# Reordering the start and the side work of an edge loop in a graph layer on one core

### What is the reference?

```python
xn = _layernorm(x, axis=-1)
x = x + gnn(xn, src, dst, edge_weight, ...) + mix(xn, ...)
x = x + ffn(_layernorm(x, axis=-1), ...)

# gnn
gathered = edge_vals[:, None] * x[cols]
new_x = jax.ops.segment_sum(gathered, rows, num_segments=N_NODES)
out1 = new_x @ hamilton1
out1 = batch norm over the nodes, gamma, beta; tanh
return out1 @ hamilton2
# mix, 8 heads of 32
qkv = (x @ w_qkv + b_qkv)
k = _ln(k, kln_g, kln_b); v = _ln(v, vln_g, vln_b)
kv = jnp.einsum('bhnd,bhne->bhde', k, v) / HW
ret = jnp.einsum('bhnd,bhde->bhne', q, kv) + x
return gelu(ret @ w1 + b1) @ w2 + b2 + x
# ffn: top 2 of 8 experts by router logits
y = gelu(xe @ W1 + b1) @ W2 + b2
```

### Which lines change?

The edge tables are made before the layer norm. In the SyncE queue the write of the indices (`src_dram`) comes first, five of the 20 zero fills go between the writes of `xn_dram`, and the other 15 behind the first four index broadcasts and three windows. The write of `xnT_dram` (6272 KB) goes in 13 pieces behind loop steps 8 to 20, and the 32 loads of the quaternion weights behind the loop. The first 24 scattered tiles use one, then two, then three accumulators. Index broadcasts have four buffers in place of three. A tile's keys and values take five steps, each of which also works on the next tiles, in place of four steps for one tile. The cost table has new numbers, and ten pieces of side work ahead of the loop become none.

```diff
-MIX_FIRST = 10
+MIX_FIRST = 0
-EARLY = 12
+EARLY = (4, 12, 24)
...
-        acc_of = [None] * T0 + [t % (N_ACC - 1) if t < EARLY else t % N_ACC for t in range(ET - T0)]
+        acc_of = [None] * T0 + [t % (1 + sum(t >= n for n in EARLY)) for t in range(ET - T0)]
...
-        mix_cost = [1.7] * sum(3 * KC + (chunk(c)[2] // P) // 2 for c in range(NCH))
-        dense_cost = [3.0, 1.0, 1.0]
+        mix_steps = sum(3 * KC + (chunk(c)[2] // P) // 2 for c in range(NCH))
+        dense_cost = [2.0, 0.5, 0.5]
         for a, b, _ in DENSE:
-            dense_cost += [1.2] * (b - a + 2) + [1.0] * (-(-HI // 4) + 1)
+            dense_cost += [0.8] * (b - a + 2) + [0.7] * (-(-HI // 4) + 1)
...
         PRODUCTS = -(-HI // 2)
-        costs = [0.7] * (1 + 4 * NT + 2) + [(1.7, 1.2)[which] for which in in_turn] + [2.6] * (2 * PRODUCTS)
+        costs = [2.0] + [2.8] * (NT + 4) + [1.0] * 2 + cost_in_turn + [2.4] * (2 * PRODUCTS)
...
# keys_tensor
-            for t in range(NT):
-                if t:
-                    e.wait_ge(s_kvcp, t)
-                for q in range(KC):
-                    e.matmul(bank[5][:, :], xnT[:, q, t * P:(t + 1) * P], Wqkv[:, q, D:3 * D], start=(q == 0), stop=False)
...
-                yield
-                yield
-                yield
-                if t:
-                    kv_add(t - 1)
-                yield
-            kv_add(NT - 1)
+            for i in range(NT + 4):
+                if i < NT:
+                    if i:
+                        e.wait_ge(s_kvcp, i)
+                    for q in range(KC):
+                        e.matmul(bank[5][:, :], xnT[:, q, i * P:(i + 1) * P], Wqkv[:, q, D:3 * D], start=(q == 0), stop=False)
...
+                if i >= 4:
+                    kv_add(i - 4)
                 yield
...
# keys_vector (tile t: sum and centre at step t+1, variance at t+2, inverse and scale at t+3)
+            for i in range(NT + 4):
+                t = i - 1
+                if 0 <= t < NT:
+                    rows, d3 = heads(kvs[:, t % 2, :]), heads(kvn[:, t % 4, :])
+                    e.wait_ge(s_kvcp, t + 1)
...
+                t = i - 2
+                if 0 <= t < NT:
+                    e.wait_ge(s_kvsq, ROOT_DONE["square", t])
+                    e.tensor_reduce(kvar2[:, t % 2, :], heads(kvq), AX.X, ALU.add).then_inc(s_kvln, 1)
+                t = i - 3
+                if 0 <= t < NT:
...
+                    e.tensor_tensor(d3, d3, spread16(krs), ALU.mult).then_inc(s_kvln, 1)
                 yield
...
# keys_scalar (square of tile i-2, root of i-3, then copy of i)
...
# vector_edges: the loop over x (bn_stats, bn_aggr, root, scale into xn_ring) moves from
# here, ahead of the edge tables,
-            for c in range(G):
...
             e.wait_ge(s_edges, EDGES)
             e.tensor_copy(src_f, raw_src).then_inc(s_split, 1)
...
             e.wait_ge(s_tables, 1)
 
+            for c in range(G):
# to behind them; the 49 pairs of transposes in tensor_edges move in the same way
...
# scalar_edges
-            e.wait_ge(s_xnT, NT)
-            e.dma_start(xnT_dram, xnT).then_inc(s_xnTd, 16)
...
# sync_edges
             e.wait_ge(s_set, SET_ZEROS)
+            e.wait_ge(s_split, 1)
+            e.dma_start(src_dram.rearrange("(g t) j -> t g j", t=P), src_f).then_inc(s_srcd, 16)
             for c in range(G):
                 a, b = c * CT, (c + 1) * CT
+                if c < 5:
+                    fill(c)
                 e.wait_ge(s_xn, b)
                 e.dma_start(xn_dram[a * P:b * P, :].rearrange("(t p) d -> p t d", p=P), xn_ring[:, c % 2]).then_inc(s_xnd[c % 2], 16)
-                if c:
-                    fill(c - 1)
-            for n in range(G - 1, 5 * N_ACC):
-                fill(n)
...
-            e.wait_ge(s_split, 1)
-            e.dma_start(src_dram.rearrange("(g t) j -> t g j", t=P), src_f).then_inc(s_srcd, 16)
...
             e.wait_ge(s_srcd, 16)
-            for q in range(3):
+            for q in range(4):
                 spread(q)
...
             for q in range(3):
                 window(q)
-            for i, wd in enumerate((w_gnn1, w_gnn2)):
...
+            for n in range(5, 5 * N_ACC):
+                fill(n)
             for q in range(NQ - 3):
...
-                spread(q + 3)
+                if 8 <= q < 8 + NCH:
+                    lo, hi, w = chunk(q - 8)
+                    e.wait_ge(s_xnT, NT)
+                    e.dma_start(xnT_dram[:, :, lo:hi], xnT[:, :, lo:hi]).then_inc(s_xnTd, 16)
+                if q + 4 < NQ:
+                    spread(q + 4)
                 window(q + 3)
+            for i, wd in enumerate((w_gnn1, w_gnn2)):
...
```

More of the change, by code:

```diff
@@ L113, in gps_layer @@
         bank = [ctx.enter_context(nc.psum_tensor(f"bank{i}", [P, 512], F32)) for i in range(8)]
-        fixed = region("fixed", 4 * P + 512 + 8 * KC + 16 + 4 + P + HI * WIDEST)
+        fixed = region("fixed", 4 * P + 512 + 8 * KC + 16 + 6 + P + HI * WIDEST)
         ident = fixed(P)
@@ L126, in gps_layer @@
         missed = fixed(1)
+        least_d = fixed(2)
         missed_i = fixed(1, dtype=I32)
@@ L162, in gps_layer @@
         third = region("third", NT * D, late)
-        work = region("work", 12992, late)
+        work = region("work", 13064, late)
         src_c = third(EG * P)
@@ L207, in gps_layer @@
         group_i = work(NG, dtype=I32)
-        bcast = work(3, QUAD * P)
+        bcast = work(4, QUAD * P)
         assert QUAD * P == 512
@@ L212, in gps_layer @@
         kvs = work(2, 2 * D)
-        kvd = work(2 * D)
+        kvn = work(4, 2 * D)
+        kvd = kvn[:, 0, :]
         kvq = work(2 * D)
-        kvn = work(2, 2 * D)
         ksum = work(16)
-        kvar = work(16)
-        kve = work(16)
+        kvar2 = work(2, 16)
+        kve = work(2, 16)
         krs = work(16)
+        kvar = kvar2[:, 0, :]
         win = work(3, D)
@@ L224, in gps_layer @@
         xn_group = work(NG, D)
-        assert 6 * 2 * D + 4 * 16 + 3 * D + D + D // 2 + T0 + NG * D <= early_end
+        assert 7 * 2 * D + 6 * 16 + 3 * D + D + D // 2 + T0 + NG * D <= early_end
         work.again()
@@ L230, in gps_layer @@
         hT_mix = work(KC, CH)
-        assert 3 * KC * CH == 6 * 2 * D
+        assert 3 * KC * CH <= 7 * 2 * D
         work.again()
@@ L234, in gps_layer @@
         at_in = work(2, NG, 2 * P)
-        assert 2 * NG * 2 * P <= 6 * 2 * D
+        assert 2 * NG * 2 * P <= 7 * 2 * D
         s_set, s_masks = sem("set"), sem("masks")
@@ L251, in gps_layer @@
         s_srcd = sem("srcd")
-        s_bc = [sem(f"bc{i}") for i in range(3)]
+        s_bc = [sem(f"bc{i}") for i in range(4)]
         s_idx, s_bt, s_Bs = sem("idx"), sem("bt"), sem("Bs")
@@ L295, in chunk @@
             return lo, hi, hi - lo
-        mix_cost = [1.7] * sum(3 * KC + (chunk(c)[2] // P) // 2 for c in range(NCH))
-        dense_cost = [3.0, 1.0, 1.0]
+        mix_steps = sum(3 * KC + (chunk(c)[2] // P) // 2 for c in range(NCH))
+        dense_cost = [2.0, 0.5, 0.5]
         for a, b, _ in DENSE:
-            dense_cost += [1.2] * (b - a + 2) + [1.0] * (-(-HI // 4) + 1)
[L303 to L306, removed]
+            dense_cost += [0.8] * (b - a + 2) + [0.7] * (-(-HI // 4) + 1)
+        in_turn, cost_in_turn, m, d = [], [], 0, 0
+        while m < mix_steps or d < len(dense_cost):
+            if d == len(dense_cost) or (m < mix_steps and m * len(dense_cost) <= d * mix_steps):
+                in_turn, cost_in_turn, m = in_turn + [0], cost_in_turn + [1.65], m + 1
             else:
-                in_turn, d = in_turn + [1], d + 1
+                in_turn, cost_in_turn, d = in_turn + [1], cost_in_turn + [dense_cost[d]], d + 1
         PRODUCTS = -(-HI // 2)
-        costs = [0.7] * (1 + 4 * NT + 2) + [(1.7, 1.2)[which] for which in in_turn] + [2.6] * (2 * PRODUCTS)
+        costs = [2.0] + [2.8] * (NT + 4) + [1.0] * 2 + cost_in_turn + [2.4] * (2 * PRODUCTS)
         mix_half, mix_rest = [], []
@@ L336, in some @@
                 next(steps, None)
+        KEY_DONE, ROOT_DONE = {}, {}
+        for i in range(NT + 4):
+            for name, t in (("sum", i - 1), ("centre", i - 1), ("variance", i - 2), ("inverse", i - 3), ("scale", i - 3)):
+                if 0 <= t < NT:
+                    KEY_DONE[name, t] = len(KEY_DONE) + 1
+            for name, t in (("square", i - 2), ("root", i - 3)):
+                if 0 <= t < NT:
+                    ROOT_DONE[name, t] = len(ROOT_DONE) + 1
         dense_uses = []
@@ L381, in kv_add @@
                 rows = TAIL if t == NT - 1 else P
-                e.wait_ge(s_kvln, 5 * t + 5)
+                e.wait_ge(s_kvln, KEY_DONE["scale", t])
                 for g in range(2):
-                    e.matmul(bank[6 + g][:, 0:P], kvn[0:rows, t % 2, g * P:(g + 1) * P],
-                             kvn[0:rows, t % 2, D + g * P:D + (g + 1) * P], start=(t == 0), stop=False)
+                    e.matmul(bank[6 + g][:, 0:P], kvn[0:rows, t % 4, g * P:(g + 1) * P],
```

(135 more changed lines are left out.)

12 lines of the change are left out of this document (6 added, 6 removed).

### What did one profiled run look like?

The page is one execution under the profiler, slowest core; times in us unless marked ns, Lnnn a source line. Parts: engine busy times, 40 slices in busy tenths (PEclk is TensorE's granted clock), DMA queues, the critical chain, the costliest instruction groups (busy, mean ns, idle before and its releaser), DMA issues. The chain is left out here.

```text
span 2470.5 us, 38103 instructions
## 1 busy us (share of the span) xinstructions
PE 1955.3 (79%) x11227; PEld 1622.0 (66%) x11251; DVE 1738.6 (70%) x5437; ACT 1129.2 (46%) x2236; POOL 1289.5 (52%) x811
## 2 busy tenths in 40 slices
PE   2238888577888887878798546796799999999995
PEld 2126565356666565566687323675499999999995
DVE  6347767777885775767343157777888888888884
ACT  2013334222233223233333201523899989999983
POOL 3115555377888878888788800000155444554442
PEclk9669999788999888989899779755699999999997
DMA  8955445377779778887999776123288888888885
GB/s 292 379 175 84 75 74 82 67 118 120 128 129 184 120 126 159 136 167 128 193 209 198 106 222 198 65 79 124 79 237 230 235 235 229 231 238 229 236 235 163
DMA packets 332265, 414.86 MB, mean 168 GB/s; under 512 B 35129, under 2 KB 273358, under 8 KB 331796
## 3 DMA queue, kind: packets, MB, share of 16 engines
q1 hardware_dynamic: 200238, 263.26, 34.2%
q0 software_dynamic: 103008, 103.83, 30.8%
q10 hardware_dynamic: 28806, 45.26, 5.7%
HBM read 257.54 MB, written 161.10 MB: 169 GB/s over the span
## 5 line engine op out<-in xcount | busy, mean ns | idle before, releaser
L1074 POOL DMA_INDIRECT acc_dram<-third x566 | 923.5, 1632 | 420.4 <-issue 252.6
L1991 POOL DMA_INDIRECT sum_dram<-node,small x112 | 196.8, 1758 | 315.6 <-DVE node L1920 261.6
L1848 PE MATMUL bank<-up_parts 128*128 128x256 f32 x2688 | 334.5, 284 | 2.4 <-DVE up_parts L1878 2.4
L1861 PE MATMUL bank<-down_parts 128*128 128x256 f32 x2688 | 335.4, 284 | 0.0
L1848 PEld LDWEIGHTS bank<-up_parts 128*128 128x128 f32 x2688 | 329.2, 193 | 2.8 <-DVE up_parts L1878 2.8
L1861 PEld LDWEIGHTS bank<-down_parts 128*128 128x128 f32 x2688 | 325.3, 191 | 0.0
L542 PE MATMUL bank<-work,third 128*128 128x256 f32 x1132 | 302.7, 414 | 14.9 <-ACT third L1027 14.9
L1027 ACT ACTIVATE third<-bank 128x512 f32<-128x512 f32 x283 | 166.3, 597 | 274.8 <-DMA acc_dram<-third 219.9
L1973 POOL DMA_INDIRECT node<-xh_dram,small x112 | 137.7, 1230 | 248.4 <-DVE small L1674 214.6
L542 PEld LDWEIGHTS bank<-work,third 128*128 128x128 f32 x1132 | 227.5, 213 | 49.5 <-ACT third L1027 15.1
L836 DVE TENSOR_TENSOR third<-work,third 128x512 f32<-128x512 f32 (+1 forms) x142 | 97.2, 684 | 194.3 <-DMA work<-src_dram 194.3
(11 more groups left out here) (268 smaller groups left out, 3298.7 us busy)
## 6 DMA issues: line engine op xcount, KB each, us to landing
turned<-in_w_up SPq DMA_DIRECT2D x56, 1024.0 KB
turned<-in_w_down SPq DMA_DIRECT2D x56, 1024.0 KB
work<-src_dram SPq DMA_DIRECT2D x141, 256.0 KB
acc_dram<-fixed SPq DMA_DIRECT2D x20, 1280.0 KB, 14.8
work<-acc_dram SPq DMA_DIRECT2D x96, 256.0 KB, 3.9
work<-xn_dram SPq DMA_DIRECT2D x146, 128.0 KB
at_dram<-turned ACTq DMA_DIRECT2D x48, 256.0 KB
work<-at_dram ACTq DMA_DIRECT2D x24, 512.0 KB
```

Of the source, the lines that this page charges most:

```text
L1074: e.indirect_dma_start(acc_dram[i], bass.IndirectOffsetOnAxis(put_i[:, t:t + 1], 0), M[:, t % (2 * QUAD), :], None, compute_op=ALU.add).th ...
L1848: k = e.matmul(ps, W1s[:, 2 * b + wp, q, h * P:(h + 1) * P], xTs[:, 2 * b + xp, q, :], start=(q == 0 and (wp, xp) == TERMS[0]), stop=(q == ...
L1861: k = e.matmul(bank[5 + c][:, 0:D], hTs[:, hp, h, c * P:(c + 1) * P], W2s[:, 2 * b + wp, h, :], start=(h == 0 and hp == 0 and wp == 0), st ...
L1991: e.indirect_dma_start(sum_dram, bass.IndirectOffsetOnAxis(slot_i[:, n:n + 1], 0), yb[:, i % 2, c, :], None, compute_op=ALU.add).then_inc( ...
```

### What were the times without the change?

| what | value |
|---|---|
| median of three runs | 2470.51 us |
| the profiled execution's own time, and its span | 2471.89 us, 2470.5 us |
| PE busy, share of the span | 1955.3 us, 79% |
| DVE busy | 1738.6 us, 70% |
| POOL busy | 1289.5 us, 52% |
| granted TensorE clock, mean of the span | 0.879 |
| zero fills of the accumulators | 20 of 1280.0 KB |
| first and last scatter of the edge loop | 174.0 and 1418.9 us |

### What happened to the run time?

Run time went down by 3.7%.

| | before | after |
|---|---|---|
| median of four runs each | 2473.1 us | 2382.5 us |
| ratio of the times, 95% interval | | 0.963 (0.9572 to 0.9687) |
| span of the profiled execution | 2470.5 us | 2386.5 us |
| first scatter of the edge loop | 174.0 us | 108.7 us |
| last scatter of the edge loop | 1418.9 us | 1330.0 us |

The kernel is 90.6 us faster by the medians. A fourth execution of the kernel before, at 2491.47 us, moved its median from 2470.51 to 2473.1 us. The profiled executions differ by 84.0 us. In them the last scatter comes 88.9 us earlier, so the gain lies wholly in the setup and the edge loop. The node stage and the experts take what they took.

A forecast was written before the change was run, and what follows sets the result against it. The prediction took DMA to bound the end of the setup and TensorE, not saturated, to be the edge loop's nearest limit. Its sum was 2470.5 - 34 (setup) - 25 (loop) = 2411 us, range 2360 to 2450.

The forecast's parts named there:

- an earlier start of the edge loop: Setup: index broadcasts go ahead of 15 fills, so first steps begin near 90 us; gain 55 - 52 + 31 = 34 us.
- the loop term: Edge loop: staggered keys and values and new costs save about 20 us from 300 to 500 us, perhaps 10 elsewhere; taken as 25.
- TensorE's busy time stays: Edge loop: the change leaves TensorE's busy time as it was; no size of its own.
- the rest of the loop: Edge loop outside 300 to 500 us: perhaps 10 us saved.
- 55 us of earlier start: End of setup: first loop steps can begin near 90 us, 55 us earlier, with the broadcasts ahead of 15 fills.
- 31 us of loop steps done meanwhile: Early loop, during the fills: three to four steps run with their side work, about 3.5 x 8.8 = 31 us.
- the time that the fills hold the fifth broadcast: Early loop: 15 fills, 19.7 MB at 379 GB/s, need 52 us, with the fifth broadcast and fourth window queued behind.
- the gain might be given back late in the loop: Contending DMA, few early accumulators and new costs crowding TensorE late give back the 34 us: 2485 us; chance of slower 0.04.

### Why was the prediction right, and where its sum was wrong?

The forecast was 2411 us, a gain of 34 us from an earlier start of the edge loop and of 25 us inside it. The measured time is 2382.5 us, a gain of 90.6 us. The direction was right; both terms were mis-sized, the one inside the loop by a factor of about three. The start was put too high and the loop too low, so the misses cancelled in part: that the sum came within 29 us of the measured time is in part luck.

**The main cause is the staggering of the keys and values.** Added to the kernel before, with only a fourth index buffer and seven fewer pieces of side work ahead of the loop beside it, it made the kernel 64 us faster (2412.15 against 2476.2 us). Taken alone out of the changed kernel, with the fourth buffer kept, it cost 61.6 us (2444.12 against 2382.5). In the stage of keys, from the first to the last matmul of keys and values, four steps that handled one tile held a chain of centre, square, variance, root, inverse and scale between VectorE and ScalarE, and TensorE stood at the end of it. The kernel before shows it from 174 to 453 us (who waited <- for whom: us in total, times, longest; L591 centres, L602 scales):

```profile
ACT work L888 <- DVE work L591: 128.7, 46, 4.7
...
PE bank L384 <- DVE work L602: 44.2, 38, 5.3
```

TensorE's 44.2 us of waiting for the scaled tile are nearly all of its 44.7 us of idle time there. With the old steps in the changed kernel TensorE was idle 36.8 of 277.0 us in the stage of keys, and with each step working on several tiles 3.6 of 231.5 us. Its busy time in the stage fell by 12.3 us as well, while its mean granted clock rose from 0.94 to 0.98 of 2.4 GHz. The matmuls of the projections, of which 176 took 92.2 us with the old steps, took 84.9 us for 177; those of the scattered tiles did not change (87.5 and 88.0 us for 112 tiles). That the clock alone explains the 12.3 us is not shown. The Trainium skill, "Trainium Architecture — The Big Picture", section Inside one NeuronCore, says that each engine has an instruction stream of its own and meets the others only through semaphores. The trace agrees: at each hand-over of the chain an engine stands, 2.49 us for TensorE in the turn that was read, and the stagger fills it with another tile's work.

**The step that failed: the size of the loop term.** The prediction named this mechanism, but took it from the stretch 300 to 500 us, whose busy share of 74.6% it lifted to the 83% of its neighbours, for 20 us. That stretch is not the stage of keys. It mixes the end of that stage with the change-over from the keys to the mixing, 453 to 489 us, where TensorE is idle for 20.9 us, and the change does nothing about that (19.8 us after). And 83% was no ceiling: in the stage of keys, from 174 to 453 us at 84%, the changed kernel reaches 98%. Cutting the windows at the first and last matmul of the keys would have shown 279.0 - 234.3 = 44.7 us of idle time there. The statement that TensorE's busy time stays missed a further part, the 12.3 us.

**The cost table: 10 us forecast for the rest of the loop, about 20 measured.** With the old table in the changed kernel it took 2402.48 us, 20.0 more, and its last scatter came 19.4 us later; the intervals of the two times overlap, so the size is uncertain. The new table places 27 more of the 566 tiles beside the keys, where one more tile costs at most 0.98 us, and 38 fewer beside mixing and dense work, where it costs 1.61.

**The earlier start: 34 us forecast, 12 to 25 measured.** With the old setup put back the kernel took 2407.48 us, 25.0 more, and its last scatter came 12.5 us later. The shape was right: the loop started earlier and then stood 43.87 us behind 15 fills in the same queue. The sum was 55 us of earlier start, less 52 us for the fills, plus 31 us of loop steps done meanwhile. Measured against the kernel with the old setup, the first one-hot matrices came 48.7 us earlier (98.74 against 147.47 us). The fifth came 62.9 us behind the first (161.65 us) in place of 27.2 (174.64 us). So the terms were 48.7 - 62.9 + 27.2 = 13.0 us, and the last scatter shows 12.5. The largest miss is the time that the fills hold the fifth broadcast. It was priced by their bytes alone, but the broadcast was issued at 146.56 us, behind 45.34 us of issuing fills, and landed 15 us later.

While fills ran, scatters that all went to the first accumulator started 9 to 11 us apart (108.71, 118.02, 128.68 and 137.81 us). The Trainium skill, "DMA: Bandwidth & Descriptors", section Issuing engines are not separate DMA queues, says that transfers from all engines run on the same 16 DMA engines and interleave. The scatters from GpSimd that slow down under fills from SyncE agree with it: in the kernel with five of the 15 late fills ahead of the fifth broadcast, the first two scatters started 9.3 us apart with fills under way (108.48 and 117.79 us), and two on one accumulator 4.7 us apart when the fills were over:

```profile
228.05 1.67 POOL L1094 DMA_INDIRECT acc_dram<-third  x1 [0.78 <-DMA acc_dram<-third]
230.29 1.56 POOL L1094 DMA_INDIRECT acc_dram<-third  x1 [0.57 <-issue]
232.74 1.56 POOL L1094 DMA_INDIRECT acc_dram<-third  x1 [0.89 <-DMA acc_dram<-third]
```

Undoing the three parts moves the last scatter by 59.9, 12.5 and 19.4 us, together 91.8, against the 88.9 us that the whole change brings. By the medians they sum to 106.6 us against 90.6, with 95% intervals of 0.3 to 0.6% (7 to 14 us) either way on each ratio. So nothing in these runs asks for a fourth cause, and one of some 15 us would not be seen in them. That the gain might be given back late in the loop, to 2485 us, did not happen: with the staggered keys in the kernel before, the 62.5 us won in the stage of keys arrived at the last scatter as 58.3 us.

### What carries over to other kernels?

Cut windows at the first and last instruction of a stage before reading a busy share from them; a stretch that mixes stages hid a stage with 45 us of idle time. Where side work passes a tile several times between two engines, let each step work on several tiles, each at another point of the chain: here that was worth about 60 us, put in or taken out. Before pricing an earlier start, look at what the queue holds next: 48.7 us of it were worth 12 to 25.

### What did the runs show that was not expected?

One more scattered tile costs at most 0.98 us beside the keys and 1.61 us beside mixing and dense work, though its own matmuls take 0.79 and 0.82 us; so where a loop's steps are placed matters even if the sum of the work is fixed. And five fills in place of 15 ahead of the fifth broadcast, with two accumulators for 64 tiles, made the kernel 33 us slower: the wait fell from 43.87 to 8.79 us and came back as 141 us of waits of ScalarE and GpSimd for scatters to land. Those waits overlap in time, so their sum is not a loss of 141 us. Long after the last fill, from 215 to 320 us, that kernel scattered 38 tiles where the changed one scattered 52, at a lower DMA share (0.67 against 0.88), so there two accumulators were too few.
